# The place of the loads in the order of the transfer queue, and of the wait for them on VectorE

**Profiler page.** One profiled execution on the slowest core, in us unless ns is written; L12 is line 12 of the kernel. 1 busy time (PEld: TensorE's weight loads), 2 busy tenths in 40 slices (PEclk: granted clock), 3 DMA queues, 4 the chain that ended last, 5 costly groups with the idle time before them and its releaser, 6 DMA issues.

```text
span 2009.8 us, 57847 instructions
## 1 busy us (share of the span) xinstructions
PE 1805.1 (90%) x19630; PEld 1572.6 (78%) x19630; DVE 1358.9 (68%) x2200; ACT 1270.8 (63%) x2179; POOL 1475.6 (73%) x1485
## 2 busy tenths in 40 slices
PE   2889999999999999899999998999989899999997
PEld 1777878787788787787877887887878777878786
DVE  7666667666667666676666676666766666766664
ACT  1666666666676666666666766666666666666674
POOL 4777777677786777776777867777777778777783
PEclk9999999999999999999999999999999999999999
DMA  7699999999999989999999999999999999999976
GB/s 246 169 254 262 263 255 260 278 254 255 264 260 274 260 257 259 251 264 276 256 257 262 257 278 257 256 264 253 254 277 262 258 267 259 269 279 263 260 207 185
DMA packets 653173, 514.53 MB, mean 256 GB/s; under 512 B 423393, under 2 KB 653025, under 8 KB 653153
## 3 DMA queue, kind: packets, MB, share of 16 engines
q1 hardware_dynamic: 653152, 514.28, 91.4%
HBM read 205.92 MB, written 205.52 MB: 205 GB/s over the span
## 4 chain that ended last, share of the span: by engine, by line
DMA 39%; PE 20%; POOL 15%; issue 9%; SPq 9%; ACT 5%; DVE 2%; POOLq 1%; ACTq 0%; DVEq 0%
DMA x_ring<-in_x_dram 39%; POOL x_lo L377 7%; POOL fp_lo L384 5%; PE y_banks L797 4%; SPq L300 3%; SPq L313 3%; PE y_banks L798 3%; PE y_banks L799 3%; ACT x_hi L509 3%; POOL wn L414 2%; PE even_bank L852 1%; ACT fp_hi L530 1%; DVE o_lo L724 1%; PE even_bank L853 1%; PE even_bank L854 1%
## 5 line engine op out<-in xcount | busy, mean ns | idle before, releaser
L377 POOL TENSOR_TENSOR x_lo<-x_ring,x_hi 128x448 fp32r<-128x448 f32 x896 | 928.9, 1067 | 386.3 <-ACT x_hi L509 386.1
L734 DVE SCALAR_TENSOR_TENSOR x_ring<-y_banks,bfuse,x_ring 128x896 f32 (+3 forms) x512 | 521.5, 1029 | 279.5 <-PE y_banks L799 278.9
L614 DVE BATCH_NORM_STATS2 stats<-x_ring 128x6 f32 (+1 forms) x896 | 512.7, 613 | 1.9 <-DMA x_ring<-in_x_dram 1.9
L797 PE MATMUL y_banks<-o_hi,wfuse_hi 128*128 128x448 f32 x898 | 377.8, 421 | 127.0 <-DVE o_lo L724 123.7
L384 POOL TENSOR_TENSOR fp_lo<-f_pair,fp_hi 128x896 f16<-128x896 f32 x224 | 425.7, 1900 | 60.7 <-ACT fp_hi L530 57.4
L533 ACT ACTIVATE o_hi<-even_bank,o_scale 128x448 fp32r<-128x448 f32 x224 | 141.9, 633 | 518.5 <-PE even_bank L854 518.5
L509 ACT ACTIVATE x_hi<-x_ring 128x448 fp32r (+1 forms) x896 | 444.2, 568 | 0.0
L852 PE MATMUL even_bank<-band_hi,ft_hi 128*128 128x96 f16 (+3 forms) x3136 | 415.9, 205 | 4.7 <-DMA ft_lo<-fp_lo 4.6
L853 PE MATMUL even_bank<-band_lo,ft_hi 128*128 128x96 f16 (+3 forms) x3136 | 412.7, 204 | 0.0
L854 PE MATMUL even_bank<-band_hi,ft_lo 128*128 128x96 f16 (+3 forms) x3136 | 410.9, 203 | 0.0
L852 PEld LDWEIGHTS even_bank<-band_hi,ft_hi 128*128 128x128 f16 x3136 | 303.7, 99 | 103.0 <-issue 103.0
(11 more groups left out here) (106 smaller groups left out, 2679.2 us busy)
## 6 DMA issues: line engine op xcount, KB each, us to landing
x_ring<-in_x_dram SPq DMA_DIRECT2D x224, 896.0 KB, 6.8
out_dram<-x_ring SPq DMA_DIRECT2D x224, 896.0 KB, 4.7
ft_hi<-fp_hi SPq DMA_TRANSPOSE x224, 5.2
ft_lo<-fp_lo SPq DMA_TRANSPOSE x224, 3.9
wconv_raw<-in_L_conv_W_conv_dram SPq DMA_DIRECT2D x1, 256.0 KB
wfuse_raw<-in_L_conv_W_fuse_dram SPq DMA_DIRECT2D x1, 128.0 KB
bfuse<-in_L_conv_b_fuse_dram SPq DMA_DIRECT2D x2, 0.5 KB
taps_row<-in_L_conv_wck_dram SPq DMA_DIRECT2D x2, 0.0 KB
```

The source lines that it names most:

```text
L377: pool.tensor_tensor(x_lo[:, s, t, 0:CHUNK], x_ring[:, t, bass.ds(at, CHUNK)], x_hi[:, s, t, 0:CHUNK].bitcast(F32), ALU.subtract).then_inc ...
L614: ins = nc.vector.bn_stats(stats[:, t, bass.ds(BN * k, BN)], x_ring[:, t, bass.ds(at, CHUNK)])
L734: ins = nc.vector.scalar_tensor_tensor(xs, y_halves[:, h, :, lo:hi], bfuse[:, h:h + 1], xs, ALU.add, ALU.add)
L797: nc.tensor.matmul(dst, w[0], m[0], start=start, stop=False)
```

**Old kernel.**

| what | value |
|---|---|
| time, median of 3 runs | 2005.45 us (2003.98 to 2015.77) |
| the profiled execution: time, span | 2011.58 us, 2009.8 us |
| granted TensorE clock, mean | 0.963 of full speed |
| busy: TensorE, GpSimd, VectorE, ScalarE | 1805.1, 1475.6, 1358.9, 1270.8 us |
| transfers: bytes, mean rate, packet time | 514.53 MB, 256 GB/s, 91.4% of 16 DMA engines' span |
| chain that ended last, by engine | DMA 39%, TensorE 20%, GpSimd 15%, issue 9%, queue of SyncE 9%, ScalarE 5%, VectorE 2% |
| of it, loads of x | 39% |

**Task.**

```python
xn = _gn(x)                                  # group norm, 32 groups of 16 channels
f  = relu(einsum('nchw,oc->nohw', xn, W_conv) + b_conv)      # 512 -> 128 channels
g  = relu(xn.mean((2, 3)) @ W_conv.T + b_conv)
kern1 = ((g * wk + bk) * wck + bck)          # 5x5 per image and channel
kern2 = ((g * wk2 + bk2) * wck2 + bck2)      # 3x3, dilation 2
o1, o2 = depthwise(f, kern1), depthwise(f, kern2)
y1 = einsum('nchw,oc->nohw', o1, W_fuse) + b_fuse            # 128 -> 256 channels
y2 = einsum('nchw,oc->nohw', o2, W_fuse) + b_fuse
return x + concatenate([y1, y2], axis=1)
```

**Modification.** SyncE waits at the head of step g until the store of group g - 2 and the load of chunk g + 11 have landed, issues the load of chunk g + 12, then the two turns, then the store of group g - 1. The store waits no longer for a load. On VectorE the rest of the odd band stands ahead of the wait for x, which now stands right ahead of the statistics (the moments).

```diff
-            def store(k, loads=True, earlier=True):
+            def store(k):
                 sp.wait_ge(y_added, Y_START + y_no(k + 1, 1))
                 sp.sem_inc(sp_paced, 1)
-                if earlier:
-
-                    sp.wait_ge(y_stored, 16 * k + START)
-                    sp.sem_inc(sp_paced, 1)
-                    sp.wait_ge(x_loaded, 16 * k + START if loads else START + 16 * (CHUNKS - AHEAD))
-                    sp.sem_inc(sp_paced, 1)
+                sp.wait_ge(y_stored, 16 * k + START)
+                sp.sem_inc(sp_paced, 1)
                 sp.dma_start(out_chunks[...], x_ring[...]).then_inc(y_stored, 16)
             def load_ahead(k):
                 m = k + AHEAD
+                if isinstance(k, int) and k == 0:
+                    sp.wait_ge(y_added, Y_START + y_no(0, 1))
+                sp.wait_ge(y_stored, 16 * k + START)
+                sp.sem_inc(sp_paced, 1)
+                sp.wait_ge(x_loaded, 16 * k + START)
+                sp.sem_inc(sp_paced, 1)
                 sp.dma_start(x_ring[...], x_chunks[...]).then_inc(x_loaded, 16)
             def step(n, j, plain):
                 g = group_no(n, j)
+                if plain or 0 < g <= CHUNKS - AHEAD:
+                    load_ahead(g - 1)
                 if plain or g + CONV_LEAD < CHUNKS:
                     transpose(g + CONV_LEAD, j + CONV_LEAD)
                 if plain or g > 0:
-                    loads = plain or g - 1 < CHUNKS - AHEAD
-                    store(g - 1, loads, plain or g > 1)
-                    if loads:
-                        load_ahead(g - 1)
+                    store(g - 1)
...
                 rest_of_band(even_bank, EVEN, even_split(g))
+                rest_of_band(odd_bank, ODD, odd_split(g))
                 if stats_on:
                     dve.wait_ge(x_loaded, loaded(image_ahead, k))
-                rest_of_band(odd_bank, ODD, odd_split(g))
+                    dve.sem_inc(dve_paced, 1)
```

More of the change, by code:

```diff
@@ L223, in build @@
         sp_paced = sem("sp_paced")
+        dve_paced = sem("dve_paced")
         odd_done = sem("odd_done")
@@ L342, in _ @@
             image(N - 1, False)
-            store(CHUNKS - 1, loads=False)
+            store(CHUNKS - 1)
             sp.wait_ge(y_stored, START + 16 * CHUNKS)
```

**Predicted.** It took the kernel to be bound by loads one after another, then by SyncE's ring: 6 x 9.5 + 11 = 68 us an image, 6 us more, adding 180 us over 30 images: 2185 us, range 2060 to 2290.

**Effect.** Run time went up by 8.8%.

The changed kernel takes 2185.12 us (median of 4 runs, 2184.58 to 2186.17) beside 2007.21 us of the kernel before (4 runs): the ratio is 1.088, with a 95% interval of 1.0845 to 1.0915. It is 8.8% slower.

A forecast was written before the change was run, and what follows sets the result against it.

The forecast's parts named there:

- closed ring: On SyncE, load, two turns, store and the store's landing follow one another, making a step 9.5 us.
- store issued 4.4 us after the load: In SyncE's queue, with only a load ahead of the turns, the store comes 4.4 us after the load (estimate).
- 4.7 us of landing: At the head of a step SyncE waits 4.7 us for the store it has just issued to land.
- The step with the norm: Its load no longer waits for the late turns; put at 11 us, against 13.5 us left for it before.
- An image: Six steps of 9.5 us and one of 11 us make 68 us, 6 us more than 61.95.
- at most 123.7 us of TensorE's waiting at the fusing matmuls: The change takes the load wait off the path through the odd band to these matmuls, at most 123.7 us.
- The way to the other side: Stores land before the next turns are ready, TensorE's work hides the ring: about 1880 us; chance of faster 0.14.

**Why the prediction was right.**

The main cause of the slowdown: SyncE, which issues every transfer in program order, was given a wait for the store it had issued just before, ahead of the load and both turns. The whole traffic of a step then runs one thing after another. After the change a step is 5.01 us from the load's issue to the store's, 4.10 us until the store has landed and 0.49 us until the next load, 9.60 us, where an ordinary step took 8.1 us before; SyncE waited 743.9 us for stores. With the wait set back by one store (and one chunk less loaded ahead), load and turns in the same order, the kernel took 1930.03 us; with the wait and the load put between the turns and the store 1947.96 us; with only the load moved behind the turns and the wait left at the head 2590.77 us. So the time follows the wait and what stands behind it, not the order of load and turns.

Point by point:

- The prediction held that an ordinary step would become a closed ring of 9.5 us: store issued 4.4 us after the load, 4.7 us of landing, 0.4 us of waits. It is 5.01, 4.10 and 0.49 us. The sum is right to 0.1 us because two terms erred by 0.6 us in opposite directions. The turns were issued until 1012.47 + 2.29 = 1014.76 us, 4.41 us after the load, but the store followed only 0.60 us later, a gap for which the sum had no term. And the store landed faster than the 4.7 us of before, when a load was issued 0.8 us behind it.
- The step with the norm was put at 11 us, since its load no longer waits for the late turns. It took 9.61 us (loads issued at 1039.24 and 1048.85 us), as long as the others, where it had been 12.3 us long before (loads issued at 1014.88 and 1027.14 us). The reason was another than the forecast's: once SyncE is the bound, the engines run ahead of it, and the norm's delay is hidden. After the change the rest of f, which the norm holds up and the second turn carries, was ready in that step at 1037.61 + 1.89 = 1039.50 us, and SyncE came to issue its turn at 1041.32 us. Where SyncE is not the bound, a load ahead of the turns did not shorten this step: with the wait set back by one store it lasted 13.37 us (loads issued at 1026.30 and 1039.67 us), because the next load stands behind the late turns all the same. Here are the rows, of SyncE's queue before, of GpSimd and SyncE's queue after, and of SyncE's queue with the wait set back:

```profile
1014.88 0.39 SPq L319 DMA_DIRECT2D x_ring<-in_x_dram  x1
```

```profile
1037.61 1.89 POOL L387 TENSOR_TENSOR fp_lo<-f_pair,fp_hi 128x896 f16<-128x896 f32 x1
...
1039.24 0.39 SPq L323 DMA_DIRECT2D x_ring<-in_x_dram  x1
...
1041.32 2.26 SPq L301 DMA_TRANSPOSE ft_lo<-fp_lo  x1
...
1048.85 0.39 SPq L323 DMA_DIRECT2D x_ring<-in_x_dram  x1
```

```profile
1026.30 0.39 SPq L323 DMA_DIRECT2D x_ring<-in_x_dram  x1
...
1039.67 0.39 SPq L323 DMA_DIRECT2D x_ring<-in_x_dram  x1
```

- An image was forecast to grow by 6 us, from 61.95 us to 68 us (six steps of 9.5 us and one of 11 us). Over six images the loads of the kernel before were issued from 412.12 to 780.30 us and those of the kernel after from 407.25 to 809.26 us: 61.4 and 67.0 us for an image, 5.6 us more, 169 us over 30 images. The medians differ by 177.9 us; the cause of the 9 us left is open. The image of before that the prediction took, 61.95 us, was 0.6 us longer than the mean, which made up for part of what the norm's step was put too long. That the forecast hit the very microsecond is luck of these small errors; the mechanism is what the runs bear out.
- The prediction said that the move on VectorE takes at most 123.7 us of TensorE's waiting at the fusing matmuls off the path, and it gave the sum for the new order no term for that. Leaving it out was right: the 123.7 us fell to 2.9 us, but with the move on VectorE alone the kernel took 2007.18 us, ratio 1.0011 to the kernel before. The same loads are waited for one instruction later.
- The way to the other side, that the store lands before the next turns are ready, so that the 123.7 us are saved and the kernel takes about 1880 us, did not come about. SyncE waited only 38.7 and 11.9 us for values to be turned but 743.9 us for stores, so the values were ready first; ScalarE waited 478.9 us and TensorE 296.4 us for turns. Its price is not borne out either: the move on VectorE alone saved nothing. A kernel well under 2000 us was within reach of the same idea, though: with the load begun at the head, but waiting for the store before the last one, it took 1930.03 us, 4.0% less than before.

The Trainium skill bears on this in "DMA: Bandwidth & Descriptors": its section "Anatomy of one DMA — SWDGE (gpsimd) path", on transfers issued from GpSimd, notes that DMA engines do not wait on semaphores, the issuing sequencer does, before it dispatches. The trace agrees, for transfers issued from SyncE: its waits for stores come to 743.9 us, and in one step after the change the values of the first turn were ready at 1016.45 + 0.95 = 1017.40 us, yet the turn was issued at 1020.60 us, after the store had landed at 1019.46 us.

The Trainium skill, in "DMA: Bandwidth & Descriptors", section "Rules for kernel authors", advises for overlap with compute to issue a DMA early and to wait on its semaphore late. The runs agree, with the issuing of other transfers in the place of compute: setting the wait one store back won 255 us against the changed kernel (2185.12 - 1930.03).

**What to carry to other kernels.**

A queue that issues in order passes each wait on to everything behind it: before moving a transfer forward, ask what its wait is for, when that was issued, and what will stand behind the wait. Here the wait for a store that was issued just before put its whole landing, 4.10 us of a step of 9.60 us, ahead of the load and both turns. The same wait set one store back, paid for with one chunk less of lead, took it off (1930.03 us); issuing the turns ahead of the wait left the landing on the path but put the turns beside it (1947.96 us). And a wait that is only moved to the next instruction, with the same transfer still setting the pace, bought nothing here (2007.18 us), even though a busy engine stopped waiting.

**What the runs showed of the hardware.**

How long SyncE needed to issue a turn went with what was still in the transfer queue. With the stores landed and no load or store ahead, in the run with the wait at the head and the load behind the turns, the two took 1.23 and 1.22 us. With one load ahead, in the kernel after, they took 1.23 and about 2.3 us, and with a store and a load just ahead, in the kernel before, 2.24 and 2.99 us.

A store's landing went with its place as well: 4.0 us by the median behind a load and two turns that were issued up to 5 us earlier, 7.0 us when a load was issued 1 us before it. Both fit a queue that is worked off in order, and the packets in the trace after show that order for load, turns and store. There a load or a store is 512 packets of 1792 bytes, and the two turns are 1792 packets of 256 bytes. From 1012.5 to 1014.5 us, 385 of the first kind start and none of the second (the load's), from 1015.5 to 1016.5 us 1031 of the second and none of the first (the turns'), and from 1017 to 1019 us 418 of the first and none of the second (the store's). How much of a store's landing is waiting in that queue and how much is a load beside it was not separated. So a landing time read from one schedule is no constant to carry to another: of the 4.7 us read before the change, 4.10, 6.92 and 7.04 us became of it in three orders of the same four transfers.
